# Expert layer on 8 cores: bias as a matmul row in each slot, gates applied at eviction, combine over pairs of tokens

**Profile.** The page is one execution under the profiler, slowest core; times in us unless marked ns, Lnnn a source line. Parts: engine busy times, 40 slices in busy tenths (PEclk is TensorE's granted clock), DMA queues, the critical chain, the costliest instruction groups (busy, mean ns, idle before and its releaser), DMA issues.

```text
span 1430.7 us, 17790 instructions; the slowest of 8 cores (1404.9 to 1430.7 us)
## 1 busy us (share of the span) xinstructions
PE 1110.2 (78%) x5880; PEld 548.0 (38%) x5880; DVE 428.7 (30%) x925; ACT 297.3 (21%) x361; POOL 253.2 (18%) x308
## 2 busy tenths in 40 slices
PE   2899999999999999568399919987957467456833
PEld 1344444444444444223144416553523233223411
DVE  3565323247444444000356541100111111101223
ACT  4566234410000011011134313321101011010100
POOL 2000101010101010000000024543533242142211
PEclk9999999999999999799799959998978788777976
DMA  9943679999999999997973288977999899798554
GB/s 232 238 149 119 105 90 124 125 151 125 140 119 136 122 136 125 140 124 128 210 244 145 89 265 281 268 192 231 305 204 200 163 183 184 168 191 189 175 162 133
DMA packets 64338, 243.50 MB, mean 170 GB/s; under 512 B 13232, under 2 KB 33832, under 8 KB 54400
## 3 DMA queue, kind: packets, MB, share of 16 engines
q0 software_dynamic: 32864, 156.88, 63.3%
q1 hardware_dynamic: 30816, 78.68, 17.7%
q10 hardware_dynamic: 576, 6.82, 1.6%
HBM read 365.06 MB, written 79.17 MB: 311 GB/s over the span
## 4 chain that ended last, share of the span: by engine, by line
PE 49%; DMA 29%; DVE 6%; issue 5%; another core or an unknown queue 3%; SPq 2%; ACT 2%; DVEq 2%; POOL 0%; ACTq 0%; POOLq 0%
PE ps L274 39%; DMA y<-yd 19%; PE ps L427 4%; DMA x<-x_all 3%; PE ps L322 3%; DMA xs<-x_all 2%; DMA yd<-stg,dst 1%; DVE xc L950 1%; DVE xc L947 1%; DMA xg<-x2d,idx 1%; SPq L1173 1%; DMA eb<-e_b 1%; DVE bn L769 1%; DMA xc<-x1d 1%
## 5 line engine op out<-in xcount | busy, mean ns | idle before, releaser
L274 PE MATMUL ps<-xlnT,wr 128*128 128x512 bf16 x2560 | 569.3, 385 | 49.2 <-DMA wr<-w_q 32.5
L274 PEld LDWEIGHTS ps<-xlnT,wr 128*128 128x128 bf16 x2560 | 252.5, 99 | 361.2 <-issue 72.1
L427 PE MATMUL ps<-ring,xg 128*128 x1840 | 359.1, 357 | 0.8 <-issue 0.6
L427 PEld LDWEIGHTS ps<-ring,xg 128*128 128x128 bf16 x1840 | 184.8, 103 | 160.8 <-issue 44.0
L1085 POOL DMA_INDIRECT yd<-stg,dst x115 | 117.1, 1019 | 337.3 <-ACT stg L604 302.1
L604 ACT ACTIVATE stg<-ps 128x416 f32<-128x416 f32 (+1 forms) x115 | 58.9, 512 | 465.8 <-PE ps L427 365.6
L322 PE MATMUL ps<-wo,yT 128*128 128x512 bf16 x512 | 116.4, 384 | 7.9 <-DVE x L762 6.7
L947 DVE SCALAR_TENSOR_TENSOR xc<-y,wgt,xc 128x416 f32<-128x416 f32 x32 | 20.9, 653 | 278.5 <-DMA y<-yd 274.5
L441 PE MATMUL ptr<-eb,gT 8*128 8x416 bf16 (+1 forms) x26 | 10.1, 388 | 116.9 <-DVE xc L938 65.4
L708 DVE SCALAR_TENSOR_TENSOR pb<-ps,bcol,kT 128x512 bf16<-128x512 f32 x64 | 47.9, 750 | 110.6 <-PE ps L274 110.6
L322 PEld LDWEIGHTS ps<-wo,yT 128*128 128x128 bf16 x512 | 49.4, 99 | 66.3 <-issue 12.1
(11 more groups left out here) (152 smaller groups left out, 637.4 us busy)
## 6 DMA issues: line engine op xcount, KB each, us to landing
e_wb<-e_w POOLq DMA_DIRECT2D x40, 832.0 KB, 47.3
xs<-x_all SPq DMA_DIRECT2D x16, 1024.0 KB, 8.8
y<-yd SPq DMA_DIRECT2D x64, 208.0 KB
wr<-w_k POOLq DMA_DIRECT2D x16, 512.0 KB, 31.2
wr<-w_v POOLq DMA_DIRECT2D x16, 512.0 KB, 17.2
wo<-w_o POOLq DMA_DIRECT2D x4, 2048.0 KB, 71.6
wr<-w_q POOLq DMA_DIRECT2D x16, 512.0 KB, 70.8
x<-x_all SPq DMA_DIRECT2D x8, 1024.0 KB, 7.2
```

The lines of the kernel that those rows point to most:

```text
L274: mm = te.matmul(ps[:, :], self.wr[seq % NR][:, dc, :], xh[:, dc, lo:lo + CH], start=(dc == 0), stop=(dc == ND - 1))
L427: mm = te.matmul(ps[:, 0:W], self.xg[j][:, dc * 128:(dc + 1) * 128], self.ring[:, bass.ds(v - self.RB, W * 2)].bitcast(BF16), start=(dc == ...
```

**Old kernel.**

| what | before |
|---|---|
| median of 3 runs | 1426.85 us (1424.63 to 1429.37) |
| profiled execution, its own time | 1432.35 us |
| its span (slowest core, core 2) | 1430.7 us |
| spans of the 8 cores | 1404.9 to 1430.7 us |
| TensorE matmul busy | 1110.2 us (78%) |
| VectorE / ScalarE / GpSimd busy | 428.7 / 297.3 / 253.2 us |
| chain that ended last | PE 49%, DMA 29% (y<-yd alone 19%), DVE 6% |
| cast pieces e_wb<-e_w | 40 of 832.0 KB, 47.3 us from issue to landing |
| wr<-w_q loads | 16 of 512.0 KB, 70.8 us from issue to landing |
| software DMA queue, 560 to 680 us | 13.84 MB, 89.2% of the 16 engines |
| weight loads of the expert layer: first and last issue | 878.1 and 1297.0 us |
| last expert matmul starts | 1408.3 us |
| 16 matmuls of one slot, at full clock | 2.71 us |
| combine step: y<-yd loads | 2 of 208.0 KB a step, 64 in all |

**Task.**

```python
x = x + attn(layernorm(x))          # linear attention, D = 2048
xf = layernorm(x)                   # then the expert layer, E = 8, top 2
logits = jnp.einsum('td,ed->te', xf, gate_w)
top_w, top_i = jax.lax.top_k(logits, 2)
top_w = softmax(top_w)
gates = zeros((T, 8)).at[arange(T)[:, None], top_i].set(top_w)
y = jnp.einsum('td,edo->eto', xf, expert_w) + expert_b[:, None, :]
x = x + jnp.einsum('te,eto->to', gates, y)
```

**Change tried.** The bias becomes a 17th matmul of each slot: a one-hot column of 8 rows (the slot's expert, `eh`) against the 8 bias rows, which lie in two buffers. The gates are brought to slot order by 16 matmuls with the one-hot matrices that give the token order, split into three bf16 parts, and ScalarE applies them as the scale of the eviction. The combine is two additions, over 256 tokens at once (two tokens in a partition), 4 for each column; the residual lies in DRAM by column chunk (`x1a`, `x1b`). 32 instead of 40 half pieces are cast ahead; the experts 4 to 7 of column 2 are read as f32 by the load itself.

```diff
-CAST = [(0, e) for e in range(4, NE)] + [(c, e) for c in (1, 2) for e in range(NE)]
+CAST = [(0, e) for e in range(4, NE)] + [(1, e) for e in range(NE)] + [(2, e) for e in range(4)]
 PIECES = [(c, e, h) for c, e in CAST for h in range(2)]
 NSTG = 4
-NXC = 3
-BIAS = [2, 5, 8, 10, 13, 16, 18, 21]
-BIAS_L = [1, 3, 5, 6, 8, 10, 12, 14]
+NG = 4
...
+        self.xc = [sb("xc0", [128, 2, 416], F32, Z), sb("xc1", [128, 2, 416], F32, GAP)]
+        self.y0 = sb("y0", [128, 2, 416], F32, Z + 3328)
...
+        self.x1a = nc.dram_tensor("x1a", [NC - 1, TO, 416], F32).ap()
+        self.x1b = nc.dram_tensor("x1b", [TO, 384], F32).ap()
...
+            if c == 0 and j == 0:
+                te.wait_ge(S("eh"), 1)
+            if j == 0:
+                te.wait_ge(self.d_eb[c % 2], 16 * (c // 2 + 1))
...
+            te.matmul(ps[:, 0:W], sm["eh"][0:NE, j:j + 1].to_broadcast([NE, 128]), self.eb[c % 2][:, 0:W],
+                      start=False, stop=True).then_inc(S("mm"), 1)
+
+        def gates():
+
+            te.wait_ge(S("hotg"), 1)
+            for i in range(2 * NTO):
+                mm = te.matmul(self.psm[:, 160:160 + 3 * NS], self.oh[:, i, :],
+                               sm["hotg"][:, i, :, :].rearrange("p a b -> p (a b)"),
+                               start=(i == 0), stop=(i == 2 * NTO - 1))
+            mm.then_inc(S("gx"), 1)
...
-                if c == 0 and j == 1:
-                    te.wait_ge(S("gbf"), 1)
-                    for t in range(NTO):
-                        tr = te.transpose(self.psm[:, :].bitcast(BF16)[0:NE, t * 128:(t + 1) * 128],
-                                          sm["gbf"][:, t, :], sm["ident"][:, :])
-                    tr.then_inc(S("gtr"), 1)
-                if 0 < c < NC - 1 and j in BIAS:
-                    bias((c - 1) * NTO + BIAS.index(j))
-                if c == NC - 1 and j in BIAS_L:
-                    bias((c - 1) * NTO + BIAS_L.index(j))
-                if c == NC - 1 and j >= 15:
-                    bias(c * NTO + j - 15)
+                if c == 0 and j == 0:
+                    gates()
...
-                         func=AF.Copy).then_inc(S("yev"), 1)
+                         func=AF.Identity, scale=sm["gs"][:, j:j + 1]).then_inc(S("yev"), 1)
...
+        s.wait_ge(S("gs"), 1)
...
+        v.tensor_scalar(out=sm["eh"][:, :], in0=sm["ej"][:, :], scalar1=sm["iota_p"][:, 0:1], scalar2=None,
+                        op0=ALU.is_equal).then_inc(S("eh"), 1)
...
+        gate = sm["wgt"][:, :, :].rearrange("p a b -> p (a b)")
+        v.tensor_copy(out=sm["gp"][:, 0, :], in_=gate)
+        v.drain()
+        v.tensor_sub(out=sm["gres"][:, 0, :], in0=gate, in1=sm["gp"][:, 0, :])
+        v.drain()
+        v.tensor_copy(out=sm["gp"][:, 1, :], in_=sm["gres"][:, 0, :])
+        v.drain()
+        v.tensor_sub(out=sm["gres"][:, 1, :], in0=sm["gres"][:, 0, :], in1=sm["gp"][:, 1, :])
+        v.drain()
+        v.tensor_copy(out=sm["gp"][:, 2, :], in_=sm["gres"][:, 1, :])
+        v.drain()
+        for k in range(3):
+            o = v.tensor_tensor(out=sm["hotg"][:, :, k, :], in0=sm["hot"][:, :, 0, :],
+                                in1=sm["gp"][:, k, :].unsqueeze(2).to_broadcast(HT), op=ALU.mult)
+        o.then_inc(S("hotg"), 1)
...
+        v.wait_ge(S("gx"), 1)
+        v.tensor_copy(out=sm["gmap"][:, :, :].rearrange("p a b -> p (a b)"), in_=self.psm[:, 160:160 + 3 * NS])
+        v.drain()
+        v.tensor_add(out=sm["gsum"][:, :], in0=sm["gmap"][:, 1, :], in1=sm["gmap"][:, 2, :])
+        v.drain()
+        v.tensor_add(out=sm["gs"][:, :], in0=sm["gmap"][:, 0, :], in1=sm["gsum"][:, :]).then_inc(S("gs"), 1)
+        for j in range(2, NS):
             untranspose3(j)
-            if j == 3:
-                v.wait_ge(S("gtr"), 1)
-                v.tensor_copy(out=self.gT[:, :, :],
-                              in_=self.psm[:, :].bitcast(BF16)[0:NE, :].rearrange("p (a b) -> p a b", a=8)
-                              ).then_inc(S("gT"), 1)
-
-        def add_bias_rows(m):
-
-            W = WC[m // NTO]
-            bank = (self.psm, self.ptr[0], self.ptr[1])[m % 3]
-            xc = self.xc[m % NXC]
-            v.wait_ge(self.d_xc[m % NXC], 16 * (m // NXC + 1))
-            v.wait_ge(S("bm"), m + 1)
-            v.scalar_tensor_tensor(out=xc[:, 0:W], in0=bank[:, 0:W], scalar=1.0, in1=xc[:, 0:W],
-                                   op0=ALU.mult, op1=ALU.add).then_inc(S("bmr"), 1)
...
         def combine(m):
-            c, t = m // NTO, m % NTO
-            W = WC[c]
-            xc = self.xc[m % NXC]
+            W = WC[m // NG]
+            xc = self.xc[m % 2][:, :, :].rearrange("p a b -> p (a b)")[:, 0:2 * W]
+            y0 = self.y0[:, :, :].rearrange("p a b -> p (a b)")[:, 0:2 * W]
+            y1 = self.y1[:, :, :].rearrange("p a b -> p (a b)")[:, 0:2 * W]
+            v.wait_ge(self.d_xc[m % 2], 16 * (m // 2 + 1))
             v.wait_ge(self.d_yl, 32 * (m + 1))
-            v.drain()
-            v.scalar_tensor_tensor(out=xc[:, 0:W], in0=self.y0[:, 0:W], scalar=sm["wgt"][:, t, 0:1],
-                                   in1=xc[:, 0:W], op0=ALU.mult, op1=ALU.add)
-            v.drain()
-            v.scalar_tensor_tensor(out=xc[:, 0:W], in0=self.y1[:, 0:W], scalar=sm["wgt"][:, t, 1:2],
-                                   in1=xc[:, 0:W], op0=ALU.mult, op1=ALU.add).then_inc(S("cmb"), 1)
...
+            v.tensor_add(out=xc, in0=xc, in1=y0)
+            v.drain()
+            v.tensor_add(out=xc, in0=xc, in1=y1).then_inc(S("cmb"), 1)
+
+        for m in range((NC - 1) * NG):
+            combine(m)
+        v.wait_ge(self.d_fx, 16 * NG)
+        for g in range(NG):
+            v.wait_ge(self.d_fy[g], 32)
+            v.tensor_add(out=self.fin[g][0][:, :, :], in0=self.fin[g][0][:, :, :], in1=self.fin[g][1][:, :, :])
+            v.drain()
+            v.tensor_add(out=self.fin[g][0][:, :, :], in0=self.fin[g][0][:, :, :],
+                         in1=self.fin[g][2][:, :, :]).then_inc(S("fout"), 1)
...
-            if 18 <= seq:
+            if 18 <= seq < 42:
                 piece()
-            if 18 <= seq < 38 and seq % 2 == 0:
+            if 18 <= seq < 34 and seq % 2 == 0:
...
-            if c < len(self.e_wb):
+            if (c, e) in CAST:
...
-            if c >= 1:
-                g.wait_ge(S("bm"), c * NTO)
-            g.dma_start(out=self.eb[:, 0:WC[c]], in_=self.e_b[:, CO[c]:CO[c] + WC[c]]).then_inc(self.d_eb, 16)
+            g.dma_start(out=self.eb[c % 2][:, 0:WC[c]],
+                        in_=self.e_b[:, CO[c]:CO[c] + WC[c]]).then_inc(self.d_eb[c % 2], 16)
...
+            s.dma_start(out=self.x1a[:, t * 128:(t + 1) * 128, :].rearrange("c p w -> p c w"),
+                        in_=self.x1[t % 4][:, 0:1664].rearrange("p (c w) -> p c w", c=4)).then_inc(self.d_x1[t % 4], 16)
+            s.dma_start(out=self.x1b[t * 128:(t + 1) * 128, :],
+                        in_=self.x1[t % 4][:, 1664:D]).then_inc(self.d_x1[t % 4], 16)
...
+        def pairs(a, g):
+            return a[g * 256:(g + 1) * 256, :].rearrange("(p i) w -> p (i w)", i=2)
+
+        def flat(b, c):
+            return b[:, :, :].rearrange("p i w -> p (i w)")[:, 0:2 * WC[c]]
+
+        def out_rows(c, g):
+            return self.y[g * 256:(g + 1) * 256, CO[c]:CO[c] + WC[c]].rearrange("(p i) w -> p i w", i=2)
...
-            if t == 0:
+            c, g = m // NG, m % NG
+            if g == 0:
                 all_rows(c)
             for k, y in enumerate((self.y0, self.y1)):
-                s.dma_start(out=y[:, 0:WC[c]],
-                            in_=self.yd[c][k * TO + t * 128:k * TO + (t + 1) * 128, :]).then_inc(self.d_yl, 16)
+                s.dma_start(out=flat(y, c),
+                            in_=pairs(self.yd[c][k * TO:(k + 1) * TO, :], g)).then_inc(self.d_yl, 16)
```

More of the change, by code:

```diff
@@ L129, in declare @@
         Z = E + 1664 * NSTG
[L130 to L137, removed]
+        GAP = B + 72 * K
+        self.xc = [sb("xc0", [128, 2, 416], F32, Z), sb("xc1", [128, 2, 416], F32, GAP)]
+        self.y0 = sb("y0", [128, 2, 416], F32, Z + 3328)
+        self.y1 = sb("y1", [128, 2, 416], F32, Z + 2 * 3328)
+        EB = Z + 3 * 3328
+        self.eb = [sb(f"eb{i}", [NE, 416], BF16, EB + 832 * i) for i in range(2)]
+        self.fin = [[sb(f"fin{g}_{k}", [128, 2, 384], F32, B + 3072 * (3 * g + k)) for k in range(3)]
+                    for g in range(NG)]
         def pack(o, end, items):
@@ L147, in declare @@
         pack(E + 4096, Z, [("hot", [128, 2 * NTO, 3, NS], BF16)])
-        pack(Z, GT, [
+        pack(GAP, GAP + 4096, [("hotg", [128, 2 * NTO, 3, NS], BF16)])
+        pack(Z, EB, [
             ("iota_f", [128, 128], BF16), ("iota_p", [128, 1], F32), ("ones", [128, 128], F32),
@@ L167, in declare @@
             ("map", [128, 3, NS], F32), ("dst0", [128, NS], F32), ("wrap", [128, NS], F32),
-            ("inv", [128, NS], F32), ("dif", [128, NTO, 2], F32), ("g0", [128, NTO, NE], BF16),
```

(142 more changed lines are left out.)

9 lines of the change are left out of this document (removed).

**Predicted.** TensorE's own queue was taken as the bound, its bias matmuls waiting for combines or the one bias buffer (150 us). Terms: 10 + 45 + 20 - 3 + 2 = 74 us, from 1426.9 to about 1353 us, range 1322 to 1392.

**Effect.** Change in run time: -6.1%.

The changed kernel takes 1338.5 and 1340.5 us, against 1424.6 to 1429.4 us before: ratio 0.9387, 95% interval 0.9347 to 0.9428, so 6.1% or some 87 us less. (Two more of its runs, 1396.2 and 1483.3 us, had the cores of one die at a lower clock; every ratio here leaves out runs of that kind.)

The account below looks back on a forecast made before the run.

Parts of the forecast that it names:

- TensorE idles only before the bias matmuls, behind the combines: From column 1 on, TensorE waits 150.0 us before bias matmuls, for a bank freed by the combines or the one bias buffer.
- The combines may lag by a column at no cost: Expert layer: combines fall from 32 steps of 208 KB to 16 of 416 KB, and running a column late costs nothing.
- Up to the last weight load 10 us, behind it 45 us: Expert layer: 10 us gained until the last weight load (1297 us), then 45 us as column 4 falls from 111 to 66.
- the marks that the prediction chose: The split of the expert layer's gain at the last weight load, 1297 us: 10 us before it, 45 us behind.
- Eight fewer pieces remove 20 us of the w_q wait: Before the attention output: eight fewer cast pieces, each some 6 us of DMA, take 20 us off a 32.5 us wait.
- the 32.5 us of idle time: Before the attention output: TensorE's wait for w_q behind a full DMA queue that also holds the cast pieces.
- 20 us for the f32 reads: Column 2: four experts read as f32 add some 20 us of DMA work, by estimate.
- a steadier flow: Up to the last weight load: longer descriptors and steadier flow save somewhat more than the 20 us of f32 reads.
- the DMA share of 0.90: Expert layer of the kernel before: DMA is 0.90 busy from 1100 to 1200 us, limiting how much waiting comes back.
- The bias takes 4 us of column 4: Column 4: 23 slots of 2.71 us, with 4 us for the bias, make 66 us of TensorE work.
- Gates cost 3 us, tail gives 2: Gates per slot needed before the first eviction cost 3 us; half as many adds and issues in the tail save 2.

**Why the prediction held in total, and which of its steps missed.**

The expert layer goes over five column chunks of the weights (here "columns"), and in each over 23 slots of 128 tokens. The combine of a column adds the two results of each token while TensorE works on the next column.

The forecast was 1353 us (1322 to 1392), from 1426.9; measured were 1338.5 and 1340.5 us. It expected 20 us less before the end of the Q projection, 3 us more for the gates, 55 us less in the expert layer and 2 us less behind it, 74 in all. In the traces (mean of the eight cores) it was 43 us less, 1 us less, 46 us less and 1 us more, 89 in all. So the total fell into the range in part by luck: the projections gave twice what was expected and the expert layer less.

**Main cause.** TensorE no longer waits in its own queue for small bias matmuls that hung on the combine, and the combine has half as many steps. In the expert layer TensorE was idle for 150.5 us before and for 75.1 us after. The layer shortened by less, from 536.8 to 490.7 us, because the change has 115 bias rows of 0.38 us (43 us) where 40 bias matmuls were (15 us at the same price): 75 less of waiting and 28 more of work, at a clock that cost as much as before (TensorE worked at its lower level for 63 us of the layer before and for 65 us after). With the number of casts held at 40, bias in the slots, gates at eviction and combine over pairs together bring the ratio to 0.9419 (0.9349 to 0.9490): nearly the whole of the measured 0.9387. The layer, first to last expert matmul and mean of the cores, is 460.4 us there; it was 536.8 us in the trace before, and 524.2 us in that of the old kernel with two bias buffers, taken on the same chip as the 460.4: a gain of 64 to 76 us.

**"TensorE idles only before the bias matmuls, behind the combines": right in the main.** With a second bias buffer as the only change the kernel before kept 138.3 us of such waits on core 2, now all for VectorE, where it had had 150.0 us, and the time stayed within its interval (0.9895 to 1.0009). So for most of these waits the pace of the combines was the cause. The single buffer was one for 8 to 9 us in column 1 (76.7 and 76.0 us with it, 67.8 with two). The combines were slow because their loads were: on core 2 of the kernel before one such load took 25.84 us among the weight loads and 3.51 us behind the last of them.

**"The combines may lag by a column at no cost": wrong.** The changed kernel with its combine put back on single tiles took 1369.2 us, ratio 0.9654. TensorE was done earlier than with the change, and on one core ten of the 32 steps were left when its last matmul began; they ran for nearly 60 us, and the tail was 72.8 us instead of 23.2. With the change the combine of column 3 ended only some 10 us before the last matmul on that core. All but the pairs gives 3.5%; another 2.7% comes only because 16 steps keep pace where 32 do not. Which part of the 3.5% is the bias row and which the gates at the eviction (they make each step two plain additions) was not run apart, nor were pairs in the kernel before.

**"Up to the last weight load 10 us, behind it 45 us": the sum near, the terms not.** The 45 us were column 4, thought to go from 111 to 66 us with TensorE never held up. It went from 119.5 to 93.7 us, 26 us less: its 23 slots take 68 us with their bias rows (2.97 us each), TensorE still idled for 19 us of it, waiting for weights and evictions, and worked 14 us of it at the lower level of its clock (1.2 of 2.4 GHz), which by estimate costs 7 us. Columns 0 to 3 fell from 417.2 to 397.0 us, 20 us less. By the marks that the prediction chose the two terms look right, 434.7 to 428.1 us from the first expert matmul to the last load's issue on core 2 and 111.3 to 70.2 us from there on, but the mark had moved: that load was issued 3 us into column 4 before and 25 us into it after. The 20 us of columns 0 to 3 are themselves a difference of larger sizes: the f32 reads cost some 30 us, not 20. With column 2 read from bf16 throughout the layer was 460.1 instead of 490.7 us.

**"Eight fewer pieces remove 20 us of the w_q wait": too small.** TensorE waits there for the weights of the Q projection, behind pieces of expert weights that are cast ahead. The projections end 43 us earlier than in the trace before, and 33 us earlier than where 40 pieces were put back into the changed kernel; some 10 us of the 43 are thus no effect that repeats. The prediction counted a part of the 32.5 us of idle time, and all of it went. It also left the clock out: between 560 and 600 us of the kernel before TensorE's granted clock was 0.84 of full, and 0.91 in the next stretch, as it fell to its lower level (1.2 of 2.4 GHz) in or right behind five of the seven waits for w_q on core 2; in the changed kernel it was 1.00 in both. The Trainium skill says the same from the other side ("TensorE: Matmul & The Clock Gate", section "What's actually happening"): the throttled state is the default and activity releases it. The traces agree that the waits cost more than their idle time. With the 40 pieces put back TensorE was idle for 25.6 us between 380 us and the end of the projections and worked 13.4 us at the lower level, against 0.8 and 0 us with the change (means of the cores): 25 us and, by estimate, half of 13.4 make 32 of the 33 us.

**The cast change as a whole is neither gain nor loss.** With 40 or with 32 pieces the changed kernel takes the same time (0.9419 and 0.9387, overlapping intervals). The 33 us before the end of Q come back as 30 us in the expert layer, because four expert tiles are then read as f32 while DMA is full; with those tiles read from bf16 instead the same kernel dropped to 1309.2 us. In the kernel before the same edit alone gave 0.9920 (0.9873 to 0.9967). The prediction booked 20 us for it as a gain of its own and set 20 us for the f32 reads against more than that from a steadier flow. There was less room than the DMA share of 0.90 in the kernel before suggested: with the bias waits gone the share of columns 2 and 3 rose from 0.89 and 0.87 to 0.97 and 0.96.

**"The bias takes 4 us of column 4": 8.5, and 43 in all.** A slot takes 2.97 us with its bias row and 2.60 without in column 4, and 3.20 and 2.81 us in the wider columns. The prediction priced the row in column 4 alone; in column 1, where TensorE is never idle, it costs its full 9 us (73.5 us with it, 64.7 without). Leaving it out everywhere took only 13 us off the layer, since in columns 2 and 3 DMA sets the pace.

**"Gates cost 3 us, tail gives 2": small and not isolated.** The last projection matmul and the first expert matmul lie 195.8 us apart before and 194.6 us after. The tail is 22.2 us before and 23.2 us after: half as many additions and loads, each double, give nothing.

**What to carry to other kernels.**

An engine's in-order queue ties unrelated paces together. When small instructions of a side chain stand in the queue of the main engine, their waits can be taken off by moving the work into what the main engine does anyway. Price that work for every place where it then stands, as it is paid in full wherever the main engine is never idle. Then look at the side chain: it becomes the end of the kernel unless it is itself fast enough. Work moved from one stage to another on a shared resource (here casts ahead of time against f32 reads later) is a gain only if the receiving stage has slack after all the other changes, not before them. A mark such as "the last load" can move with the change: compare the same pieces of work. Two changes in one diff need one run each before either is given the credit.

**What the runs showed of the hardware.**

- A load that turns f32 into bf16 on the way costs more than its written size tells: four expert tiles read as f32 and not as bf16, with the same 150.06 MB in the software queue's row and 10.2 MB more of HBM reads by the page (361.65 against 351.43 MB), lengthened a DMA-bound stage by 31 us.
- A scatter of one slot took 24 us among weight loads and 2.09 us alone; a load of 208 KB issued by another engine took 25.84 and 3.51 us.
- A matmul with 8 rows behind sixteen with 128 rows, in the same sum, lengthened the slot by 0.37 us at 384 columns (2.60 to 2.97 us) and by 0.38 us at 416 (2.81 to 3.20 us), more than twice what one of the sixteen takes (0.16 and 0.18 us). Its record reads 0.34 us, and the chain shows 0.26 us for it.
- Idle time before the w_q loads cost more than itself: the granted clock was 0.84 and 0.91 in two stretches of 40 us, against 1.00 without the waits, and 25 us of idle time went with projections that ended 33 us later.
